# A small encoder tower: the steps behind the last unit's scores in another order, and other banks for the last attention

## The edit

The drained steps 64 and 65 of the pipeline are no longer run as steps; their pieces are written out behind step 63 on every engine in another order. GpSimd does the factors of the first normalisation ahead of unit 62's last two low parts, the factors of the third ahead of unit 63's last two, and each head sum one step earlier. VectorE does the first encoder output ahead of unit 61's update, the second unit's statistics ahead of the attention rows, and takes the experts' low parts 2 and 3 out of the attention into the end of step 63 and behind it. ScalarE normalises the attention's first rows before it copies the last unit's sums; TensorE turns these rows before the last `sum_keys`, and makes the last output behind the attention's first two scores. The attention's outputs (OB) go to the rough scores' banks (2 and 3), the third and fourth turn of the experts to bank 4 (TB), and the groups of rows for the experts to banks 6 and 7.

```diff
@@ -102,8 +102,10 @@
         TT = bank[6]
         OT = bank[7][:, :].rearrange("p (c d) -> p c d", c=NC)
 
-        OB = [t[:, 0:258].rearrange("p (c d) -> p c d", c=2) for t in bank[6:8]]
-        EW = [XB, XB, bank[2], bank[3]]
+        OB = [t[:, 0:258].rearrange("p (c d) -> p c d", c=2) for t in SA]
+
+        GT = bank[6:8]
+        EW = [XB, XB, TB, TB]
         EMB = [bank[i] for i in (1, 2, 6, 7)]
         LOGIT = TB[:, 0:NC * E].rearrange("p (c e) -> p c e", e=E)
         CUM = TB[:, 0:NC * E].rearrange("p (c e) -> p c e", e=E)
@@ -274,7 +276,7 @@
             if n > 0:
                 eng.wait_ge(s, n)
 
-        STEPS = range(-4, NU + 2)
+        STEPS = range(-4, NU)
 
         def encode_turns(eng, after, b):
             js = slice(b * NC, (b + 2) * NC)
@@ -446,7 +448,9 @@
                 if q == 1:
                     pe.wait_ge(ew_ready, 1)
                 if q == 2:
-                    pe.wait_ge(max_ready, NC * NU)
+                    pe.wait_ge(tl_ready, NU)
+                if q == 3:
+                    pe.wait_ge(ew_ready, 3)
                 for k in range(4):
                     mm = pe.transpose(EW[q][:, k * P:(k + 1) * P], ew[:, 4 * q + k, :], ident)
                 mm.then_inc(ew_turned, 1)
@@ -473,7 +477,6 @@
                 if is_unit(now): scores(now, 3)
                 if is_unit(nxt2): project(nxt2)
                 if n == NU - 1: turn_experts(2)
-                if n == NU - 1: turn_experts(3)
                 if is_unit(last): sum_keys(last, 3)
 
             pe.wait_ge(onehot_ready, 1)
@@ -485,14 +488,18 @@
             embeddings(3)
             for n in STEPS:
                 step(n)
+            output(NU - 2)
+            sum_keys(NU - 1, 0)
+            sum_keys(NU - 1, 1)
+            turn_experts(3)
+            sum_keys(NU - 1, 2)
             turn_rows(0, "y")
-
+            sum_keys(NU - 1, 3)
 
             def tail_values(b, kc):
                 pe.wait_ge(tail_exp, NC * b + kc + 1)
-                if kc == 0:
-
-                    pe.wait_ge(*((h1_ready, b) if b else (x_updated, NU)))
+                if kc == 0 and b:
+                    pe.wait_ge(h1_ready, b)
                 for c in range(NC):
                     mm = pe.matmul(OB[c // 2][:, c % 2, :], prob[kc][:, c * P:(c + 1) * P], val[b][:, kc, :],
                                    start=(kc == 0 and c % 2 == 0), stop=(kc == NC - 1), skip_group_check=True)
@@ -511,6 +518,7 @@
 
             def attend(b):
                 tail_scores(b, 1)
+                if b == 0: output(NU - 1)
                 if b == 2: logits(0)
                 tail_values(b, 0)
                 tail_scores(b, 2)
@@ -527,6 +535,8 @@
                 pe.wait_ge(turned_copied, TURNS.index((b, "x3")) + 1)
                 if b:
                     pe.wait_ge(group_ready, b)
+                else:
+                    pe.wait_ge(ew_ready, 4)
                 for c in range(NC):
                     mm = pe.matmul(LOGIT[:, c, :], zT[:, b, c * P:(c + 1) * P], cols[:, ROW_SW:ROW_SW + E],
                                    start=True, stop=True)
@@ -547,12 +557,12 @@
 
                 if j < NT:
                     pe.wait_ge(xg_ready, j + 1)
-                    if j == 0:
-                        pe.wait_ge(ew_ready, 4)
+                    if j == 1:
+                        pe.wait_ge(x_updated, NU)
                     if j >= 2:
                         pe.wait_ge(grouped_ready, j - 1)
                     for a in range(4):
-                        mm = pe.transpose(SA[j % 2][:, a * P:(a + 1) * P], xg[j % 2][:, a, :], ident)
+                        mm = pe.transpose(GT[j % 2][:, a * P:(a + 1) * P], xg[j % 2][:, a, :], ident)
                     mm.then_inc(grouped, 1)
 
             def experts(j):
@@ -680,7 +690,6 @@
                 if is_unit(nxt2): t_high(nxt2)
                 if n == NU - 1:
                     experts_high(2)
-                    experts_high(3)
                 if is_unit(last): copy_sums(last)
                 if is_unit(now): exps_high(now, 2)
 
@@ -713,8 +722,11 @@
             waves(3)
             for n in STEPS:
                 step(n)
+            exps_high(NU - 1, 3)
+            experts_high(3)
             normal_rows(0, "y")
             turned_copy(0, 0)
+            copy_sums(NU - 1)
 
 
             def attention_exps(b):
@@ -750,7 +762,7 @@
                 act.wait_ge(grouped, j + 1)
                 if j >= 2:
                     act.wait_ge(expert_out, j - 1)
-                act.copy(th[j % 2][:, :], SA[j % 2][:, :]).then_inc(grouped_high, 1)
+                act.copy(th[j % 2][:, :], GT[j % 2][:, :]).then_inc(grouped_high, 1)
 
             attention_exps(0)
             attention_exps(1)
@@ -924,8 +936,8 @@
                 if is_unit(nxt): maxima(nxt, 0)
                 if is_unit(nxt): maxima(nxt, 1)
                 if pair_of(n, 2) is not None: low_weights(pair_of(n, 2))
+                if n == NU - 1: encoder_output(0)
                 if is_unit(last2): update(last2)
-                if n == NU - 1: encoder_output(0)
                 if is_unit(nxt): maxima(nxt, 2)
                 if is_unit(nxt): maxima(nxt, 3)
                 if has_norm(nxt2): rows_high(nxt2)
@@ -953,17 +965,11 @@
                 if n == NU - 2:
                     heads_norm(0)
                 if n == NU - 1:
+                    heads_norm(1)
                     attention_rows(0)
-                    heads_norm(1)
                     attention_square(0)
                     encoder_output(1)
-                if n == NU:
-                    attention_rows(1)
-                    heads_norm(2)
-                    attention_square(1)
-                    encoder_output(2)
-                if n == NU + 1:
-                    heads_norm(3)
+                    experts_low(2)
 
             def experts_low(q):
                 dve.wait_ge(ew_high, q + 1)
@@ -1027,6 +1033,14 @@
 
             for n in STEPS:
                 step(n)
+            update(NU - 2)
+            experts_low(3)
+            heads_norm(2)
+            attention_rows(1)
+            attention_square(1)
+            encoder_output(2)
+            update(NU - 1)
+            heads_norm(3)
 
             def attended(b):
 
@@ -1094,7 +1108,7 @@
 
             def grouped_low(j):
                 dve.wait_ge(grouped_high, j + 1)
-                dve.tensor_tensor(tl[j % 2][:, :], SA[j % 2][:, :], th[j % 2][:, :].bitcast(F32),
+                dve.tensor_tensor(tl[j % 2][:, :], GT[j % 2][:, :], th[j % 2][:, :].bitcast(F32),
                                   ALU.subtract).then_inc(grouped_ready, 1)
 
             def add_experts(j):
@@ -1120,10 +1134,8 @@
             experts_input(0)
             attention_rows(3)
             attention_square(3)
-            experts_low(2)
             attended(1)
             attended_norm(1)
-            experts_low(3)
             experts_input(1)
             route(0)
             attended(2)
@@ -1224,10 +1236,9 @@
             def step(n):
                 now, nxt3, last = n, n + 3, n - 1
                 if has_norm(nxt3): z_factors(nxt3)
+                if n == NU - 1: norm_factors(0)
                 if is_unit(last): exps_low(last, 2)
-                if n == NU: norm_factors(2)
                 if is_unit(last): exps_low(last, 3)
-                if n == NU - 1: norm_factors(0)
                 if pair_of(n, 4) is not None: fold_matrix(pair_of(n, 4))
                 if pair_of(n, 3) is not None: weight_biases(pair_of(n, 3))
                 if pair_of(n, 2) is not None: output_weights(pair_of(n, 2))
@@ -1235,8 +1246,8 @@
                 if is_unit(now): exps_low(now, 0)
                 if n == NU - 1: norm_factors(1)
                 if is_unit(now): exps_low(now, 1)
-                if NU - 3 * B <= n < NU:
-                    head_sum((n - NU) // B + 3, n % B)
+                if NU - 3 * B <= n + 1 < NU:
+                    head_sum((n + 1 - NU) // B + 3, (n + 1) % B)
 
             pool.wait_ge(setup, 1)
             pool.wait_ge(times_ready, 1)
@@ -1248,6 +1259,9 @@
             output_weights(0)
             for n in STEPS:
                 step(n)
+            norm_factors(2)
+            exps_low(NU - 1, 2)
+            exps_low(NU - 1, 3)
             for n in range(3, len(NORMS)):
                 norm_factors(n)
 
```

## The program it belongs to

```python
for each head h:
    x = time_encoding(times) + type_emb[event_types]
    for l in range(L):
        xn = layernorm(x, g[l], b[l])
        q, k, v = xn @ wq[l] + bq[l], xn @ wk[l] + bk[l], xn @ wv[l] + bv[l]
        a = softmax(masked(q @ k.T / sqrt(D)))
        x = x + (a @ v) @ wo[l] + bo[l]
h = layernorm(heads.mean(0), final_scale, final_bias)
x = layernorm(h);  h = h + softmax(x @ x.T) @ x
x = layernorm(h);  h = h + ffn(x)      # top-1 of 16 experts, capacity int(1.2 * B * S / 16),
                                       # multiplied by the route's probability
```

## The kernel as it stood

| | us |
|---|---|
| time, median of 3 runs (lowest, highest) | 732.86 (731.78, 733.76) |
| the profiled execution's own time | 731.37 |
| its span in the trace | 729.6 |
| TensorE (PE) busy in 600 to 610 / 610 to 620 / 620 to 630 / 630 to 640 us | 10.00 / 5.79 / 4.59 / 9.00 |
| granted TensorE clock in these stretches (1.00 is full) | 1.00 / 0.80 / 0.50 / 0.85 |
| VectorE (DVE) busy in them | 5.60 / 7.96 / 8.58 / 5.50 |
| GpSimd (POOL) busy in them | 8.55 / 6.76 / 3.80 / 2.41 |
| TensorE busy over the span | 691.4 (95%) |

### One profiled run, no edit

The page is one execution under the profiler, slowest core; times in us unless marked ns, Lnnn a source line. Parts: engine busy times, 40 slices in busy tenths (PEclk is TensorE's granted clock), DMA queues, the critical chain, the costliest instruction groups (busy, mean ns, idle before and its releaser), DMA issues.

```text
span 729.6 us, 12756 instructions
## 1 busy us (share of the span) xinstructions
PE 691.4 (95%) x3703; PEld 560.0 (77%) x3707; DVE 577.7 (79%) x1917; ACT 564.8 (77%) x1107; POOL 493.5 (68%) x643
## 2 busy tenths in 40 slices
PE   3689999999999999999999999999999997699998
PEld 2468888888888888888888888888878785467886
DVE  7875555568888888888888888888888876766896
ACT  2467777689999999999999989899888874357652
POOL 3356776687888888888888887878999977311000
PEclk9999999999999999999999999999999998699999
DMA  6310000000000000000000000000000000000000
GB/s 185 113 59 16 0 16 1 16 1 15 1 16 1 16 1 15 1 15 2 15 1 17 1 15 5 12 8 9 4 12 1 1 1 0 2 0 2 14 23 22
DMA packets 14741, 12.04 MB, mean 17 GB/s; under 512 B 1648, under 2 KB 12464, under 8 KB 14512
## 3 DMA queue, kind: packets, MB, share of 16 engines
q1 hardware_dynamic: 14432, 10.71, 4.8%
q10 hardware_dynamic: 240, 0.52, 0.2%
HBM read 7.02 MB, written 1.05 MB: 11 GB/s over the span
## 4 chain that ended last, share of the span: by engine, by line
PE 80%; POOL 10%; DVE 5%; ACT 2%; issue 2%; DMA 0%; SPq 0%; DVEq 0%; POOLq 0%; ACTq 0%
PE bank L401 7%; PE bank L370 7%; PE bank L391 7%; PE bank L389 7%; PE bank L390 7%; PE bank L403 7%; PE bank L402 7%; PE bank L410 7%; POOL pl L1197 4%; PE bank L350 3%; PE bank L568 2%; PE bank L359 2%; PE bank L569 2%; PE bank L570 2%; PE bank L361 2%
## 5 line engine op out<-in xcount | busy, mean ns | idle before, releaser
L1197 POOL TENSOR_TENSOR pl<-prob,ph 128x512 fp32r<-128x512 f32 x256 | 328.9, 1298 | 64.2 <-ACT ph L658 64.0
L858 DVE CUSTOM_DVE_ANT_0 bank<-bank,key_mask 128x512 f32<-128x512 f32 x256 | 172.3, 714 | 67.4 <-PE bank L370 67.0
L651 ACT ACTIVATE prob<-bank,key_bias 128x512 f32<-128x512 f32 x256 | 175.9, 687 | 63.0 <-PE bank L391 56.5
L658 ACT CAST ph<-prob 128x512 fp32r<-128x512 f32 x256 | 157.2, 615 | 0.0
L401 PE MATMUL bank<-ph,rh 128*128 128x512 f32 x256 | 111.9, 437 | 4.5 <-POOL pl L1197 4.5
L389 PE MATMUL bank<-th,zh 128*128 128x512 f32 x256 | 105.1, 410 | 0.0
L403 PE MATMUL bank<-pl,rh 128*128 128x512 f32 x256 | 101.4, 396 | 0.0
L402 PE MATMUL bank<-ph,rl 128*128 128x512 f32 x256 | 101.0, 394 | 0.0
L391 PE MATMUL bank<-th,zl 128*128 128x512 f32 x256 | 100.9, 394 | 0.0
L390 PE MATMUL bank<-tl,zh 128*128 128x512 f32 x256 | 100.5, 393 | 0.0
L370 PE MATMUL bank<-zh,th 128*128 128x512 f32 x256 | 91.6, 400 | 2.5 <-DVE mcol L858 1.6
(11 more groups left out here) (173 smaller groups left out, 1290.9 us busy)
## 6 DMA issues: line engine op xcount, KB each, us to landing
X<-X SPq DMA_DIRECT2D x4, 768.0 KB, 3.8
zT<-in_mask_BS_i SPq DMA_DIRECT2D x1, 1024.0 KB, 5.0
w_raw<-in_L_tok_Wq SPq DMA_DIRECT2D x16, 64.0 KB
w_raw<-in_L_tok_Wk SPq DMA_DIRECT2D x16, 64.0 KB
w_raw<-in_L_tok_Wv SPq DMA_DIRECT2D x16, 64.0 KB
w_raw<-in_L_tok_Wo SPq DMA_DIRECT2D x16, 64.0 KB
out_h<-acc_out SPq DMA_DIRECT2D x16, 64.0 KB, 1.5
x<-in_x ACTq DMA_DIRECT2D x1, 256.0 KB, 3.5
```

The costliest lines, as they stand in the source:

```text
L651: act.activation(prob[kc][:, :], SC[kc % 2][:, :], ACT.Exp, bias=key_bias[:, u % B * NC + kc:u % B * NC + kc + 1]).then_inc(exp_done, 1)
L658: act.copy(ph[kc][:, :], prob[kc][:, :]).then_inc(ph_ready, 1)
L858: dve.tensor_tensor_reduce(out=sa, in0=sa, in1=key_mask[:, u % B, :], scale=1.0, scalar=-3e38, op0=ALU.add, op1=ALU.max, accum_out=mcol[:, ...
L1197: pool.tensor_tensor(pl[kc][:, :], prob[kc][:, :], ph[kc][:, :].bitcast(F32), ALU.subtract).then_inc(pl_ready, 1)
```

## A guess before measuring

The prediction took the order of work, a chain through VectorE's encoder outputs and GpSimd's factors and low parts, as the limit, not any engine's throughput. Gains of 4.3 and 1.0 us gave 732.9 - 5.3 = 727.6 us, range 724.5 to 730.8.

## On the chip

The edit hardly moved the run time (-0.29%).

| | before | after |
|---|---|---|
| time, median of 9 runs each (lowest, highest), us | 733.04 (731.30, 733.76) | 730.61 (729.55, 732.53) |
| ratio to before, 95% interval | | 0.9971 (0.9958 to 0.9983) |
| profiled execution's own time / its span, us | 731.37 / 729.6 | 730.82 / 729.0 |

The account below looks back on a forecast made before the run.

Parts of the forecast that it names:

- second output (4.8 us as before): VectorE's second encoder output, after the second unit's statistics and square: taken to last 4.8 us as before, ending at 620.3 us.
- first output 605.7 to 610.4: VectorE's first encoder output, right behind the first factors: forecast to run from 605.7 to 610.4 us; before, it started at 608.22.
- First factors done at 605.6 us: GpSimd's first normalisation factors, computed ahead of two low parts (2.54 us): forecast done at about 605.6 us.
- Delayed update at 611.9 us: The update put behind VectorE's first encoder output: forecast to end at 611.9 us.
- second unit's square at 615.5: The second unit's statistics and square, between delayed update and second encoder output: forecast done at 615.5 us.
- Second output's end at 620.3 us: End of VectorE's second encoder output: forecast at 620.3 us, 4.2 us earlier than before.
- From there to the first values 10.0 us: New chain from the second output's end (620.3 us) through experts' low part and third turn to first attention values, about 630.3.
- the strongest way to the other side: TensorE and ScalarE wait in order for the experts' last turn: first values near 636 us, kernel about 735; slower given 0.05.
- First values 4.3 us earlier: The attention's first values on TensorE: forecast at about 630.3 us in place of 634.57, 4.3 us won.
- 1.0 us from the experts' low parts that leave the attention: In batch 1 an expert low part (0.68 us) leaves VectorE's path to the waiting values; with its twin 1.0 us counted.
- Takes one head sum out of this stretch: One head sum leaves the stretch of the encoder outputs; named among the change's effects, with no size of its own.

## Afterwards

### Why the prediction was right in its direction and wrong in its size

The forecast was 727.6 us, 5.3 us faster; measured were 730.61 us, 2.4 us faster (ratio 0.9971, 0.9958 to 0.9983). That this lies just inside the upper end of the range, 730.8, is luck: nothing in the forecast's sum allowed for what took the rest of the gain.

**The main cause of the gain** is that the attention's first values no longer wait for the last unit's update, because their outputs have banks of their own, and that GpSimd's new order brings the attention's rows early enough for that to count. With only the outputs put back in their old banks the kernel took 732.79 us against 732.73 before, with 1.52 us of waiting for the update in front of the first values. With only GpSimd's old order put back it took 731.61 us. Neither half brings the 2.4 us without the other: the values start behind the later of the two, the update and the rows' chain. What the new order of VectorE, ScalarE and TensorE is worth by itself was not tried.

**The step that failed** is "second output (4.8 us as before)" and, ahead of it, "first output 605.7 to 610.4". The forecast took an encoder output's duration from the trace of before, where one low part of GpSimd stood beside its normalisation. The new order puts three low parts beside the first normalisation and two beside the second: 3.99 and 2.95 us in place of 2.01 and 1.98. The outputs, up to the end of their statistics, took 6.8 and 5.7 us, not 4.7 and 4.8, and at the second one's end the kernel was 2.4 us behind the forecast, the larger part of what is missing. An experiment shows the cause: with the low parts held until the normalisation had ended, and nothing else changed, both normalisations took 1.1 us, both outputs 4.8 us (part of the blocking moved on to a later sum) and the kernel 728.2 us, 4.5 us faster than before. In that trace the first values came 31.3 us behind the first turn of the experts' weights, an event ahead of the changed part that all traces share; the forecast's times put them at 31.1, and the changed kernel had 33.2. The Trainium skill's page "SBUF — State Buffer", section "Who interferes with whom", says that VectorE and GpSimd share a port pair as an exclusive lock: when a VectorE instruction runs in a mode that takes both ports, which `tensor_scalar` can enter, the one of the two that comes second does not go slower, it stands until the other's instruction has ended. The changed kernel's trace agrees, piece by piece: three pieces that take about 0.3 us each alone took 1.23, 1.33 and 1.33 us, each up to the end of a low part of 1.3 us.

Point by point, with the times of the changed kernel's trace moved by the 2.12 us by which it was late at that first turn:

- First factors done at 605.6 us: 605.64. Right; it won 2.5 us, of which the first normalisation gave back 2.0.
- Delayed update at 611.9 us, second unit's square at 615.5: 613.7 and 616.6. Late by the first output.
- Second output's end at 620.3 us, 4.2 us earlier than before: 622.7, 1.8 us earlier.
- From there to the first values 10.0 us, through the experts' last turn, its copy, the rows' normalisation, their turn, the last sum and two scores: 9.7 us. Right, and so the strongest way to the other side, that this in-order wait eats the gain, did not come about. TensorE stood 4.95 us before that turn, but because VectorE came late. (The 735 us given for that way is more than its own times make: first values at 636 us in place of 634.57 add 1.4 us to 732.9, which is 734.3.)
- First values 4.3 us earlier: 2.1 us.
- 1.0 us from the experts' low parts that leave the attention: 0.6 us by the end of the span (0.5 us at the third batch row's values).
- "Takes one head sum out of this stretch" was counted as a gain alone. Every head sum moved by a step, and the steps from unit 51 on became 0.5 us longer; with only the head sums put back that part was as before, and the kernel took 730.85 us.

The path was right, and the tail, from the experts' first turn to the end, is shorter by what the forecast named; the size was not: 2.7 us in the tail in place of 5.3, less 0.5 us ahead of it.

### What to carry to other kernels

When work moves on one engine, ask what it will run beside in its new place. Where a trace shows a short instruction on VectorE that ends each time GpSimd's ends, its duration belongs to that neighbourhood and not to the instruction: cost the move with the duration that it has beside the new neighbour, here 1.2 to 1.3 us for every piece that a low part met and 0.28 us for one that met none. To compare two traces of which one had a different start, measure from an event that both share, just ahead of the change.

### What the runs showed of the hardware

- The blocking can move on. With the low parts held behind the normalisation, they met the sum of two tiles in SBUF that followed, 1.65 us in place of 0.69, and were themselves kept by the product before it, 1.78 us in place of 1.30. The Trainium skill's page "SBUF — State Buffer", section "Who interferes with whom", says that a VectorE instruction with two inputs in SBUF contends with a GpSimd instruction that reads SBUF. The trace agrees, by these two pairs.
- TensorE's clock came back at different moments behind nearly the same work. The first scores, two matmuls of 128x512, started 6.0 us behind the experts' last turn in every kernel with the new order. They took 1.18 us in the changed kernel and 1.23 us with the old banks, where TensorE had stood 4.95 us before that turn; 1.64 us with the low parts held (5.88 us); 1.92 us with GpSimd's old order (5.92 us) and 1.91 us with the head sums put back (7.77 us). Up to 0.7 us of a single trace hangs on this. The longer waits go with the longer scores, but one trace of each does not show whether the wait is the reason or chance.
- The clock also differed in unchanged code: 0.82 and 0.84 of full speed between 45 and 55 us in the changed kernel's trace and 0.83 in the one with the old banks, 1.00 in the one of before and in the other three. Between the changed kernel's trace and the one of before this was worth 1.25 us. Two spans of single executions should not be set against each other for a difference of this size.
